# A message-passing stage: the gathers of 49 blocks of node values in seven groups, three of them between the first scatters

## The edit

The 49 gathers form seven groups of seven blocks, each with its own semaphore. Groups 0 to 3 (28 gathers) are issued ahead of the first step's scatters, group 4 ahead of the second step's, group 5 ahead of the fourth's, group 6 ahead of the fifth's. VectorE builds the table group by group, group g in the round of the first step that could need one of its blocks (`ml_step`: steps 0, 1, 3, 5, 7, 8, 10). TensorE's picks wait for as many groups as their step can need. The work itself is the same.

```diff
+ML = 7
+    ml_size = NB // ML
+    ml_step = [max(0, -(-(ml_size * g - G + 1) // G)) for g in range(ML)]
+    ml_before = [0, 0, 0, 0, 1, 3, 4]
+    assert ml_size * ML == NB and all(b <= max(0, s - 4) for b, s in zip(ml_before, ml_step))
...
             def table(st):
-                if not isinstance(st.i, int) or st.i:
-                    return
-                e.wait_ge(r["got"], 16 * NB)
-                ch(e.tensor_copy(small[:, :, HEADS:2 * HEADS], r["ml"][:, :, 0:HEADS]))
-                ch(e.tensor_scalar(r["l"][:, :, :], r["ml"][:, :, HEADS:], 1e-16, None, ALU.add))
-                ch.wait()
-                ch(e.reciprocal(small[:, :, 2 * HEADS:3 * HEADS], r["l"][:, :, :]))
-                ch.wait()
-                e.sem_inc(r["table_ok"], 1)
+                for g in range(ML):
+                    if ml_step[g] == st.i:
+                        at_g = slice(ml_size * g, ml_size * (g + 1))
+                        e.wait_ge(r[f"got{g}"], 16 * ml_size)
+                        ch(e.tensor_copy(small[:, at_g, HEADS:2 * HEADS], r["ml"][:, at_g, 0:HEADS]))
+                        ch(e.tensor_scalar(r["l"][:, at_g, :], r["ml"][:, at_g, HEADS:], 1e-16, None, ALU.add))
+                        ch.wait()
+                        e.reciprocal(small[:, at_g, 2 * HEADS:3 * HEADS], r["l"][:, at_g, :]).then_inc(r["table_ok"], 1)
...
             def pick(st):
                 blocks = slot_values(kn, e, kn.slot_regs["tensor"], st, 96)
-                if isinstance(st.i, int) and st.i == 0:
-                    e.wait_ge(r["table_ok"], 1)
+                e.wait_ge(r["table_ok"], sum(step <= st.i for step in ml_step))
...
-            for b in range(NB):
-                e.indirect_dma_start(r["ml"][:, b, :], None, kn.run_ml[:, :],
-                                     bass.IndirectOffsetOnAxis(ap=r["at"][:, b:b + 1], axis=0), bounds_check=EP - 1
-                                     ).then_inc(r["got"], 16)
+            def last_values(g):
+                for b in range(ml_size * g, ml_size * (g + 1)):
+                    e.indirect_dma_start(r["ml"][:, b, :], None, kn.run_ml[:, :],
+                                         bass.IndirectOffsetOnAxis(ap=r["at"][:, b:b + 1], axis=0), bounds_check=EP - 1
+                                         ).then_inc(r[f"got{g}"], 16)
 
             def send(st):
+                for g in range(ML):
+                    if ml_before[g] == st.i:
+                        last_values(g)
                 wait_step(e, r["msg_ok"], st)
```

More of the change, by code:

```diff
@@ L1245, in l0_messages @@
                       ("ml", [P, NB, 2 * HEADS], F32), ("meta", [P, RING, G, META], F32), ("turns", [32, SLOTS], I32)],
-               sems=["at_ok", "got", "table_ok", "spare", "hot", "turned", "ohT_ok", "picked", "rows_ok", "a_ok", "exp_ok", "msg_ok",
-                     "loaded", "meta_ok"] + [f"ld{c}" for c in range(8)] + [f"sent{j}" for j in range(4)])
+               sems=["at_ok", "table_ok", "spare", "hot", "turned", "ohT_ok", "picked", "rows_ok", "a_ok", "exp_ok", "msg_ok",
+                     "loaded", "meta_ok"] + [f"ld{c}" for c in range(8)] + [f"sent{j}" for j in range(4)]
+                    + [f"got{g}" for g in range(ML)])
 def l0_sums(kn):
```

## What the kernel has to compute

```python
s_i = xl @ W_att[:hc]
s_j = xl @ W_att[hc:]
alpha = s_i[row] + s_j[col] + b_att
alpha = jnp.where(alpha >= 0, alpha, 0.2 * alpha)
amax = jax.ops.segment_max(alpha, row, num_segments=n)
alpha = jnp.exp(alpha - amax[row])
asum = jax.ops.segment_sum(alpha, row, num_segments=n)
alpha = alpha / (asum[row] + 1e-16)
xh = xl.reshape(n, H, C)
msg = alpha[:, :, None] * xh[row]
out = jax.ops.segment_sum(msg, col, num_segments=n)
```

## Baseline

| | |
|---|---|
| median of 3 runs | 6751.79 us (6742.71 to 6757.51) |
| the profiled execution | 6754.94 us, span 6753.2 us |
| VectorE idle before L1122, released by the scatters' DMA | 592.9 us |
| busy in the span | PE 66%, DVE 65%, POOL 62%, ACT 39% |

### Its profile

One profiled execution on the slowest core, in us unless ns is written; L12 is line 12 of the kernel. 1 busy time (PEld: TensorE's weight loads), 2 busy tenths in 40 slices (PEclk: granted clock), 3 DMA queues, 4 the chain that ended last, 5 costly groups with the idle time before them and its releaser, 6 DMA issues. The chain is left out here.

```text
span 6753.2 us, 106320 instructions
## 1 busy us (share of the span) xinstructions
PE 4476.6 (66%) x25123; PEld 3504.4 (52%) x25124; DVE 4380.0 (65%) x14435; ACT 2612.9 (39%) x7316; POOL 4177.1 (62%) x4981
## 2 busy tenths in 40 slices
PE   7777777304555554664666666767677765999997
PEld 6566666303444443553555554345555554666665
DVE  7677777443444444667444445878888876877777
ACT  2355555203333333665000002933344335544443
POOL 0277777726777775344777774027777762777774
PEclk9888888655555556887666667978888886877787
DMA  1255555564111113541333331013333321333332
GB/s 65 69 148 152 150 148 148 90 57 53 54 54 54 54 54 91 131 122 40 79 79 80 79 79 46 0 51 80 79 79 79 80 64 44 75 73 74 74 74 54
DMA packets 834312, 533.11 MB, mean 79 GB/s; under 512 B 588596, under 2 KB 741000, under 8 KB 833416
## 3 DMA queue, kind: packets, MB, share of 16 engines
q1 hardware_dynamic: 702152, 261.57, 17.7%
q0 software_dynamic: 131648, 265.56, 14.1%
HBM read 399.11 MB, written 127.68 MB: 78 GB/s over the span
## 5 line engine op out<-in xcount | busy, mean ns | idle before, releaser
L1367 POOL DMA_INDIRECT l2e_rows<-l_rows,columns x832 | 794.0, 954 | 594.8 <-POOLq L226 341.4
L1367 POOL DMA_INDIRECT spare<-l_rows,k_dst_of x784 | 743.1, 948 | 387.0 <-issue 237.0
L1233 POOL DMA_INDIRECT dst_rows<-l0d_out,l0d_idx x832 | 804.4, 967 | 271.8 <-issue 241.2
L834 POOL DMA_INDIRECT src_records<-sort_rec,sort_idx x784 | 775.2, 989 | 312.1 <-issue 230.6
L1367 POOL DMA_INDIRECT table<-l_rows,k_dst_of x784 | 743.2, 948 | 294.2 <-issue 238.8
L1192 PE MATMUL l0d_pX<-table,l0d_ohT 128*128 x1664 | 461.6, 458 | 44.8 <-ACT l0d_ohT L1210 12.6
L2231 PE MATMUL l2e_pV<-l2e_rows,ident 128*128 128x512 f32 x416 | 278.9, 758 | 312.9 <-DMA l2e_rows<-l_rows,columns 308.8
L1182 PE MATMUL l0d_pT<-identb,l0d_oh 128*128 128x128 bf16 x832 | 125.6, 306 | 494.5 <-DVE l0d_oh L1158 494.5
L1605 DVE TENSOR_TENSOR l1e_prod<-l1e_pG,table 128x512 f32<-128x512 f32 x196 | 135.5, 692 | 481.2 <-issue 468.6
L1192 PEld LDWEIGHTS l0d_pX<-table,l0d_ohT 128*128 128x128 f32 x1664 | 393.5, 326 | 98.1 <-issue 98.1
L1575 PE MATMUL l1e_pG<-k_weights,table 64*128 64x128 f32 x1568 | 205.7, 398 | 345.1 <-DVE l1e_prod L1605 343.7
(11 more groups left out here) (416 smaller groups left out, 13311.0 us busy)
## 6 DMA issues: line engine op xcount, KB each, us to landing
l0m_rows<-dst_rows SPq DMA_DIRECT2D x196, 264.0 KB, 2.8
sort_rows<-lo_rows SPq DMA_DIRECT2D x196, 256.0 KB
sort_rec<-rec SPq DMA_DIRECT2D x98, 472.0 KB
l2e_lrow<-dst_local SPq DMA_DIRECT2D x208, 128.0 KB
table<-src_records SPq DMA_DIRECT2D x196, 128.0 KB
table<-src_records SPq DMA_DIRECT2D x196, 100.0 KB
dst_rows<-l0d_out,l0d_idx POOLq DMA_INDIRECT x832
l2e_rows<-l_rows,columns POOLq DMA_INDIRECT x832
```

What stands on the lines that cost most here:

```text
L834: e.indirect_dma_start(kn.by_src_rec[:, :], bass.IndirectOffsetOnAxis(ap=r["idx"][:, st.quad, j:j + 1], axis=0), r["rec"][:, st.quad, j, : ...
L1233: e.indirect_dma_start(kn.by_dst[:, :], bass.IndirectOffsetOnAxis(ap=r["idx"][:, st.quad, j:j + 1], axis=0), r["out"][:, st.quad, j, :], N ...
L1367: e.indirect_dma_start(r["rows"][:, i % ring, j, 0:width], None, table[:, :], bass.IndirectOffsetOnAxis(ap=columns[:, i * G + j:i * G + j ...
```

## Measured

About level: a run takes 0.38% more time than it did.

| | before | after |
|---|---|---|
| median, 12 runs of each | 6752.65 us (6737.88 to 6761.81) | 6780.66 us (6763.06 to 6785.74) |
| ratio | | 1.0038, 95% interval 1.0027 to 1.0048 (+18 to +32 us) |
| the profiled execution, its span | 6754.94, 6753.2 us | 6760.4, 6758.7 us |

The change makes the kernel 0.4% slower. GpSimd in time, of the kernel after (start us, us, operation, [idle before <-releaser]): the first and the last gather ahead of the scatters, the first step's four scatters with a late gather behind them, the last scatter. They answer to the earlier trace rows.

What follows compares the result with a forecast made beforehand. The prediction took GpSimd's queue to bound the scatter stage: +27.7 us for 21 gathers among the scatters, -6.8 us for an earlier first scatter, in sum +21 us, 6772 us (+0.3%). Range 6760 to 6782 us.

Steps and rivals of the forecast that it cites:

- What sets the time: Layer 0's message scatter stage: GpSimd's queue sets the pace, so 21 gathers among scatters cost 21 x 1.32 = +27.7 us.
- What comes back: Start of the scatter stage: the first scatter comes earlier, near 1560.5 instead of 1567.34 us, -6.8 us.
- The rival: Metadata loads: fewer gathers end them 20 us earlier, giving 6752 us; chances stated: faster 0.03, within 0.2% 0.14.
- microsecond or so: Start of the scatter stage: this much more gained if 21 fewer gathers lighten the metadata loads.
- The later groups' waits: VectorE, tenth to thirteenth round: its waits for late gathers cost nothing, two or three steps of scatters being ready.
- The sum: Whole kernel: +27.7 - 6.8 = +21 us, 6772 us (+0.3%), later stages only shifted.

## Review

### Why the prediction was right

**What sets the time.** The prediction said that GpSimd's issue of the scatters bounds the stage, so that each gather put among them costs its own 1.32 us, 27.7 us for 21. This is the main cause of the slower time. In two profiles that agree within 1.2 us ahead of the stage and behind it (the matched profiles), the stretch from first to last scatter took 1053.7 us before and 1082.2 us with the change, +28.4 us, and 27.9 of them are the 21 gathers with their issue; with all gathers put back ahead, and the rest of the change kept, it took 1054.2 us, and the kernel measured no slower than before (1.0001, 0.9991 to 1.0012). With 28 gathers among the scatters it took 1093.9 us. Behind the first scatter GpSimd never stood more than 0.31 us in the stretch, the time of an issue, in any of these profiles. The Trainium skill, GPSIMD Engine Reference, section "When to use GPSIMD", says that a DMA issued through GpSimd has its descriptors written by a pair of that engine's cores. The traces agree as far as they go: most gathers take the engine for 1.01 us and most scatters for 0.96 us, plus 0.3 us, ahead of the first scatter or among them; which cores do it no run here shows.

**What comes back.** The prediction held that the first scatter can't follow the 28th gather, because the metadata fields are told of at about 60 us into the stage; it gave 6.8 us back and perhaps one more (its own terms, a pick at 1549.5 us and 11.2 us from there to the scatter, give 6.6). Measured: 7.4 us (7.8 us in an earlier pair of profiles). GpSimd's idle time ahead of its first scatter grew from 18.3 to 38.5 us: the time of 21 gathers was added to a wait whose end came only 7.4 us earlier. With SyncE reporting each eighth of the fields as it landed, this idle time fell to the 0.3 us of an issue and the changed kernel to 0.9981 of the one before (0.9970 to 0.9991); the same early report in the kernel before, where the first pick waits for the 49th gather, gained nothing (1.0009, 0.9998 to 1.0021). So late gathers cost 19.8 us of the stage while the fields are reported late, and save 17.5 us when both kernels have the early report.

**The rival, that the gathers hold up the loads of the fields by some 20 us,** was rightly given little. With 21 gathers fewer beside them, the first metadata copy came 58.7 us after the first gather instead of 59.9 us: 1.2 us, the "microsecond or so" of the forecast. With all 49 put back ahead it came at 59.8 us, with 28 fewer at 58.1 us. The Trainium skill, Trainium Kernel Development and Optimization, section "Key Constraints", says that DMAs from all queues run on the same 16 DMA engines and interleave, so some hold-up was to be expected; the 1.2 us agree with that, but no run here shows that the shared engines are their cause.

**The later groups' waits.** The forecast was that they cost nothing. VectorE did stand 32.7 us for three late groups, and GpSimd, once the first scatter was out, never stood more than 0.31 us at a time. The table by groups is free by itself, shown by the kernel with all gathers ahead.

**The sum.** Forecast +21 us. In the matched profiles the stage, and the span too, grew by 19.8 us: +28.4 in the stretch, -7.4 at the start, and -1.3 from the last scatter to the next stage's first load, which the forecast didn't have. The ratio of the runs says +25.7 us (18 to 32), the medians differ by 28.0 us, and four runs beside the later experiments say 1.0047 (1.0029 to 1.0066). Both intervals hold 21 us. Yet some 8 us of the 28.0 aren't accounted for, and both profiled executions of the change are the shortest of their series, so the matched profiles may show less than the usual cost. The gap isn't peculiar to late gathers: against the kernel before, the medians of all five altered kernels timed later stand further up than their stages do, by 4.1 us (the change), 5.0 us (28 late gathers), 7.0 us (the change with the early report), 7.2 us (the kernel before with the early report) and 9.7 us (all gathers ahead). With four to ten runs of each, spread over 20 us or more, this may be chance, or a small cost outside the stage; no run decides it. The measured median, 6780.66 us, lies at the upper edge of the stated range (6760 to 6782): the mechanism gave its middle, 6772, and that the rest still fitted in was partly luck.

### What to carry to other kernels

Splitting work off the front of a stage pays only if the engine that does it is the one that the next work waits for. Here the same queue issued gathers and scatters, so its work was conserved, and only its idle gap (18 us) could be won; moving work out of the front made that gap wider, because something else, the late report on the fields, still held its far edge. So before moving work, ask what else must be there before the gap can close, and shorten that first: with the fields reported early the gap closed and the kernel became 0.2% faster than before.

### What the runs showed of the hardware

- In the kernel before, each metadata load (an eighth, 98 x 128 pieces of 48 bytes) but the first, which took 0.4 us, held SyncE's queue about 8.7 us while it was issued, 61 us for the eight. A wait that stands behind such issues in program order reports late, even if its own data has long landed: with the wait moved up, the first eighth could be used 9.5 us into the stage instead of 59.9 us.
- The 832 scatters of the stage, four for each of 208 steps, kept GpSimd from 800.7 to 804.4 us busy in eight profiles, and it stood 0.3 us before each but the first: moved work is paid in full on an engine in that state.
- The part of the program ahead of the stage, with the same code, took between 1461.9 and 1484.2 us in eight profiles. A change of 20 us can hide in that if only one pair of spans is compared; here the first pair differed by 5.5 us where the matched pair differed by 19.8 us.
